# Shift rows directly behind the mask rows in the attention stacks

## The diff under test

The shift rows move from 96 and 97 to 66 and 67. The stacks are 68 rows high; the maxima contract rows 0 to 65, the scores rows 0 to 67. Rows 66 to 95, zeros in k, are gone. GpSimd sets rows 64 to 67 of each q and k stack to 1.0, in two memsets for each group instead of three, and the waits on their count follow. The q rows 66 and 67 and the k rows 64 and 65 are overwritten by copies before they are read.

```diff
--- before.py
+++ after.py
@@ -22,9 +22,9 @@
 
 
 ROW_MASK = 64
-ROW_MAX = 96
-ROWS_SCORE = 96
-ROWS_SHIFTED = 98
+ROW_MAX = 66
+ROWS_SCORE = 66
+ROWS_SHIFTED = 68
 
 
 
@@ -362,7 +362,7 @@
                 mc, part = g // 2, slice(64 * (g % 2), 64 * (g % 2) + 64)
                 if at_start:
 
-                    sp.wait_ge(stack_set, 3 * g + 3)
+                    sp.wait_ge(stack_set, 2 * g + 2)
                     sp.wait_ge(S["mrow_lo"], 1)
                 for r, src in enumerate((mrow_hi, mrow_lo)):
                     sp.dma_start(words(ks[g][ROW_MASK + r:ROW_MASK + r + 1, :, :]),
@@ -419,7 +419,7 @@
                     sp.wait_ge(S["m_red"], at("m_red", b, TT * h + 1))
                     if first and k == 0:
 
-                        sp.wait_ge(stack_set, 12)
+                        sp.wait_ge(stack_set, 8)
                     fill_group(*{0: (b, 3), 8: (b + 1, 1), 12: (b + 1, 2)}[k])
                 if k == 0 and not first:
                     load_last(b - 1)
@@ -542,12 +542,10 @@
 
             def stack_rows(g):
 
-                for i, (rows, value) in enumerate(((qs[g][ROW_MASK:ROW_MAX, :, :], 1.0),
-                                                   (ks[g][ROW_MASK:ROW_MAX, :, :], 0.0),
-                                                   (ks[g][ROW_MAX:ROWS_SHIFTED, :, :], 1.0))):
-                    pool.memset(rows.bitcast(F32), value).then_inc(stack_set, 1)
-
-                    pool.wait_ge(stack_set, 3 * g + i + 1)
+                for i, stack in enumerate((qs[g], ks[g])):
+                    pool.memset(stack[ROW_MASK:ROWS_SHIFTED, :, :].bitcast(F32), 1.0).then_inc(stack_set, 1)
+
+                    pool.wait_ge(stack_set, 2 * g + i + 1)
 
             pool.wait_ge(ones_set, 3)
             piece("ls_next", 0, 0)
```

## The program it belongs to

```python
xn = layer_norm(x, norm_w, norm_b)
q = (xn @ q_w + q_b).reshape(Bx, Tx, H, -1)
k = (xn @ k_w + k_b).reshape(Bx, Tx, H, -1)
att = jnp.einsum('bnhl,bmhl->bnmh', q, k)
mask = src_mask.reshape(Bx, 1, Tx, 1)
att = att + (1.0 - mask) * -1000000.0
att = jax.nn.softmax(att, axis=2)
v = ((xn @ v_w + v_b) * src_mask[:, :, None]).reshape(Bx, Tx, H, -1)
y = jnp.einsum('bnmh,bmhl->bnhl', att, v).reshape(Bx, Tx, Dx)
e = jax.nn.silu(emb) @ emb_w + emb_b
scale, shift = jnp.split(e[:, None, :], 2, axis=2)
h = layer_norm(y, sb_norm_w, sb_norm_b) * (1.0 + scale) + shift
return x + jax.nn.silu(h) @ out_w + out_b
```

## Baseline

| | before |
|---|---|
| time, median of 3 | 505.53 us |
| the profiled execution's own time | 506.53 us |
| its span | 504.8 us |
| TensorE matmuls busy | 416.2 us (82%) |
| VectorE busy | 336.0 us (67%) |
| ScalarE busy | 273.7 us (54%) |
| GpSimd busy | 97.0 us (19%) |
| TensorE on the chain that ended last | 60% |
| VectorE on that chain | 17% |
| granted TensorE clock, 20 to 40 us | 0.67 |
| granted TensorE clock, 40 to 60 us | 0.51 |
| granted TensorE clock, 60 to 80 us | 1.00 |
| mean granted TensorE clock | 0.887 |

### Its profile

How to read it: one execution, slowest core, us unless ns; L and a number is a source line. 1 busy time by engine, 2 the same in 40 slices (tenths; PEclk the granted TensorE clock), 3 DMA queues, 4 the chain that set the end, 5 groups by cost and what they waited for, 6 DMA issues and landing times.

```text
span 504.8 us, 6379 instructions
## 1 busy us (share of the span) xinstructions
PE 416.2 (82%) x2033; PEld 248.4 (49%) x2033; DVE 336.0 (67%) x776; ACT 273.7 (54%) x510; POOL 97.0 (19%) x220
## 2 busy tenths in 40 slices
PE   3748989998998999969989999699799969237843
PEld 0513735333455666635556666356456634135723
DVE  5568678677777877757878777577777432553543
ACT  3310477544668657565686575757666766212521
POOL 6962020000034210021342100213230022101000
PEclk9765699999989999979989999799999979665876
DMA  7599610484280039052800390418000001100001
GB/s 221 201 124 107 114 17 1 73 99 69 63 146 1 1 57 116 13 74 71 162 1 2 55 116 16 74 50 142 1 2 1 4 1 42 62 0 1 0 1 42
DMA packets 22329, 29.56 MB, mean 59 GB/s; under 512 B 3404, under 2 KB 12436, under 8 KB 22296
## 3 DMA queue, kind: packets, MB, share of 16 engines
q1 hardware_dynamic: 21030, 28.11, 32.5%
q10 hardware_dynamic: 1074, 1.05, 0.6%
q0 software_dynamic: 192, 0.01, 0.0%
HBM read 9.75 MB, written 2.10 MB: 23 GB/s over the span
## 4 chain that ended last, share of the span: by engine, by line
PE 60%; DVE 17%; ACT 11%; issue 5%; POOL 3%; DMA 2%; SPq 1%; ACTq 0%; DVEq 0%
PE w_ps L1069 15%; PE m_ps L1242 12%; PE y_ps L1270 10%; PE s_ps L1254 8%; DVE negmax L994 5%; PE w_ps L1092 4%; DVE stats_last L747 2%; ACT zn L659 2%; ACT probs L687 2%; PE m_ps L1069 2%; ACT k_sb L627 1%; PE w_ps L1210 1%; DMA k_stack<-qk_lo 1%; PE w_ps L1202 1%; ACT x_in L659 1%
## 5 line engine op out<-in xcount | busy, mean ns | idle before, releaser
L994 DVE TENSOR_REDUCE negmax<-m_ps 128x1 f32<-128x512 f32 x256 | 170.4, 684 | 77.9 <-PE m_ps L1242 77.3
L687 ACT ACTIVATE probs<-s_ps 128x512 f32<-128x512 f32 x256 | 147.5, 597 | 121.9 <-PE s_ps L1254 121.3
L1242 PE MATMUL m_ps<-k_stack,q_stack 96*128 96x512 f32 x256 | 124.8, 497 | 16.7 <-DVE negmax L994 9.0
L1254 PE MATMUL s_ps<-q_stack,k_stack 98*128 98x512 f32 x256 | 105.9, 418 | 3.1 <-ACT probs L687 2.9
L1242 PEld LDWEIGHTS m_ps<-k_stack,q_stack 96*128 96x128 f32 x256 | 52.0, 203 | 93.2 <-DVE negmax L994 58.9
L1270 PE MATMUL y_ps<-probs,v_aug 128*32 128x512 f32 x512 | 72.8, 636 | 0.0
L1254 PEld LDWEIGHTS s_ps<-q_stack,k_stack 98*128 98x128 f32 x256 | 49.7, 196 | 15.6 <-ACT probs L687 9.2
L464 POOL TENSOR_TENSOR newton_last<-rstd_last 128x4 f32<-128x4 f32 x27 | 5.3, 198 | 246.1 <-DVE rstd_last L763 244.7
L1092 PE MATMUL w_ps<-ident,zn 128*128 128x128 f32 x88 | 22.0, 356 | 24.9 <-ACT zn L659 24.5
L1069 PE MATMUL w_ps<-w_hi,at_hi 128*128 128x256 f32 (+1 forms) x78 | 26.6, 341 | 7.0 <-DVE at_lo L875 4.2
L1092 PEld LDWEIGHTS w_ps<-ident,zn 128*128 128x128 f32 x88 | 13.5, 171 | 33.6 <-issue 26.1
(11 more groups left out here) (249 smaller groups left out, 679.3 us busy)
## 6 DMA issues: line engine op xcount, KB each, us to landing
q_stack<-qk_hi SPq DMA_DIRECT2D x32, 128.0 KB
q_stack<-qk_lo SPq DMA_DIRECT2D x32, 128.0 KB
k_stack<-qk_hi SPq DMA_DIRECT2D x32, 128.0 KB
k_stack<-qk_lo SPq DMA_DIRECT2D x32, 128.0 KB
x_res<-in_x SPq DMA_DIRECT2D x4, 512.0 KB, 5.9
out<-x_res SPq DMA_DIRECT2D x4, 512.0 KB, 3.0
x_in<-in_x SPq DMA_DIRECT2D x3, 512.0 KB, 3.8
embw<-in_L_cond_emb_w SPq DMA_DIRECT2D x1, 1024.0 KB, 7.9
```

Source lines behind the costliest of these rows:

```text
L687: act.activation(probs[:, k % 2, j, :], s_ps[j % 2][:, :], ACT.Exp).then_inc(S["exp"], 1)
L994: dve.tensor_reduce(negmax[:, g % 2, TT * j + t:TT * j + t + 1], m_ps[M_BANK[TT * h + t]][:, :], AX.X, ALU.max, negate=True).then_inc(S["m ...
L1242: pe.matmul(m_ps[M_BANK[TT * h + t]][:, :], qs[g][0:ROWS_SCORE, j, P * t:P * t + P], ks[g][0:ROWS_SCORE, j, :], start=True, stop=True).the ...
L1254: pe.matmul(s_ps[j % 2][:, :], ks[g][0:ROWS_SHIFTED, j, P * c:P * c + P], qs[g][0:ROWS_SHIFTED, j, :], start=True, stop=True).then_inc(S[" ...
```

## Timing with the edit

Change in run time: +3.2%.

The changed kernel takes 524.77 us (median of 4 runs, 520.31 to 528.8) against 506.07 us before (4 runs, 504.53 to 508.5): a ratio of 1.0325, 95% interval 1.0284 to 1.0366. Between the medians it is slower by 18.7 us. The profiled execution is the slowest of the four (528.8 us, span 527.1 us) and is left out of the ratio, as it lies more than 1.5% above the fastest, so the loss to go by is 3.3%, and 18.7 us is on the large side. A kernel shown further down, with the same heights and a span of 523.0 us, gives the same picture.

The account below looks back on a forecast made before the run. The prediction took the kernel to be bound by a loop of TensorE, VectorE and ScalarE. Lower heights and fewer memsets each counted 0, with at most 0.5 us gained at start-up, giving 505.3 us, range 502.5 to 508.7.

Parts of the forecast that it names:

- first step: Maxima and scores matmuls on TensorE: rows show no price for height (427, 418 and 497 ns for 128, 98, 96 rows).
- the term for the lower heights: Maxima and scores on TensorE: 66 and 68 rows instead of 96 and 98 change the time by 0.
- the shorter start: GpSimd at start-up: four of twelve memsets removed, about 1.8 us each; term 0, at most 0.5 us gained.
- The way to the other side: TensorE's granted clock follows rows in use: 15 us more at low clock cost 7 us, giving 512.5 us; chance 0.15.

Follow-up runs that it names:

- A kernel shown further down: The changed kernel with three memsets for each group instead of two, as before the change, heights still 66 and 68: 524.94 us, ratio 1.0336.

## Afterwards

### Why the prediction was wrong

The main cause: with fewer rows in its matmuls, TensorE was granted the low clock more of the time. The kernel became 18.7 us slower, 506.07 to 524.77 us (3.3%), with no wait added and none of these matmuls made longer at a given clock. The mean granted clock fell from 0.887 to 0.847, which is 161 us instead of 114 us at 1.2 GHz. Making the scores of the changed kernel 128 rows high, with added rows of zeros in k against ones in q, brought back 506.05 us and a clock of 0.884; the same kernel with its scores at 68 rows and the same three memsets took 524.94 us at 0.839. Lowering the maxima of the old kernel alone from 96 to 66 rows cost 11.9 us (1.2 to 2.6% by the interval).

Point by point:

- The prediction's first step was that a matmul of 512 columns takes as long with 66 rows as with 96. It held: at a clock of 1.00, 463 against 465 ns for the maxima, and 397 ns for scores of 68 and of 98 rows. The Trainium skill, "TensorE: Matmul & The Clock Gate", in its section "Why this matters for your kernels", says that a matmul of 32 rows takes the time of one of 128; the trace agrees for these heights.
- From that the prediction put the term for the lower heights at 0 for the kernel as a whole. This is the step that failed. Equal durations at equal clocks say nothing of which clock will be granted, and the durations it compared all came from the kernel before, which has these matmuls at one pair of heights only. Between 60 us and the last 88 us the same matmuls took 357 us at a clock of 0.96 before and 380 us at 0.89 after (375 us at 0.89 in the changed kernel with its third memset put back). Products that the diff doesn't touch slowed down too: those against v from a mean of 636 to 682 ns.
- The prediction said that the shorter start was worth nothing. That held: GpSimd's busy time fell by 6.9 us (97.0 to 90.1) and the first mask row left 0.78 us sooner (16.36 instead of 17.14 us), but the first rows of q left at 22.70 instead of 22.52 us. With the third memset put back the changed kernel took 524.94 us, as slow as without.
- The way to the other side was named rightly, the granted clock following how many rows are in use, but as a rival with a chance of 0.15 and priced with 15 us more at the low clock, which made 512.5 us. There were 47 us more in the profiled executions, so the term was mis-sized by a factor of three in the extent of low time. The price of 0.47 us for each of them was, if anything, too high. The two profiled executions give 0.47 as well (22.3 us more span for 47 us), but that is in part luck: the changed kernel's other three executions, and the four with its third memset put back, give 0.34 to 0.44 against the same one of before. The range, up to 508.7 us, had no room for that extent.

The profile before held hints that were not weighed: TensorE held 60% of the chain that ended last, its matmuls take about half as long at one level as at the other (0.23 against 0.43 us), and in the dense middle of the program the clock line had an 8, a 7, an 8 and two more 7s among its nines. In three of these five slices TensorE was busy for 6 tenths only; in the changed kernel the clock falls to 5 and 6 tenths in slices with 7 and 8 tenths busy, and to 7 in slices with 9. That such dips mark a kernel which lower heights will hurt is a reading made afterwards; no run here tests it on another kernel.

In the section "Why this matters for your kernels" of "TensorE: Matmul & The Clock Gate" the Trainium skill advises against idle gaps of TensorE between bursts of matmuls, and its "Part 1: The HAM clock gate" says that the clock is set by how busy TensorE has recently been. Busy time as the trace counts it did not tell the kernels apart: ahead of the fall at 71 us TensorE was busy for 8.66 of 9 us where the clock then fell (scores of 68 rows), and for 8.56 of 9 us where it stayed (the same kernel with scores of 128 rows), and over the 2 us around the fall for 1.58 us in both. Here the measurement decides: height has a part in it.

What stays open: how the chip weighs rows. The number of 32-row blocks in use doesn't explain it alone, since 96 and 66 rows both lie in three and the 30 rows between them cost 1.2 to 2.6%; whether a fourth block adds something of its own wasn't tried. Between a sum of 134 rows and one of 194 two equal steps fit the intervals; above 194 the relation flattens, as 30 more rows gained only 0.5%. Whether the numbers in the rows matter wasn't tried with anything but ones against zeros; rows of that kind are enough to hold the clock. The two matmul kinds were varied with 512 columns only, in this one kernel.

### What to carry to other kernels

Before trimming rows off matmuls "because they are only zeros", look at the granted clock. If it drops from full speed while TensorE is busy, the rows in use may be what holds it; the trim saves no time per matmul, and here it cost 3.3%. Conversely, extra rows of zeros cost nothing per matmul here (397 ns for scores of 68, 98 and 128 rows at a clock of 1.00), and a kernel with a low clock in dense stretches may gain from them, up to a point. In this one 60 rows in the scores were worth 18.9 us, and 30 on top of the old heights about 2 us.

Price a possible loss of clock by the extent of dense work that it can reach, not by the one transition that the trace happens to show.

### What was not expected of the hardware

- The granted clock depends on the height of the matmuls, with TensorE as busy ahead of a fall (8.66 of 9 us) as where none came (8.56). Its mean over the span is 0.84 to 0.85 with 134 rows in maxima and scores together, 0.86 to 0.87 with 164, 0.88 to 0.90 with 194 and 0.89 to 0.90 with 224.
- The rows that hold it may be zeros in one operand and ones in the other.
- It can fall to 1.2 GHz with hardly a gap: TensorE was busy for 10.78 of 11 us, then the clock was 0.54 for the next 15 us. From 70 to 72 us TensorE was busy for 1.57 us, much as in the kernels whose clock stayed (1.58 and 1.71).
- A GpSimd memset of 4 rows takes as long as one of 32 or of 64: 1.80 us for 2048 elements a row. The two memsets of group 0 in k, 32 and 2 rows high, took 3.99 us together.
